# Inverse deviations by logarithm and exponential from one activation table set, instead of square root and reciprocal

## The chip, the cores and the metric

The kernel runs on one core of a Trainium2 chip. The metric is the device time in microseconds (us) of one execution. A core has TensorE (PE, with its weight loads PEld), VectorE (DVE), ScalarE (ACT), GpSimd (POOL) and SyncE (SP), each with its own program. They meet only at semaphores.

## The reference

`x` has 6250 rows of 256. The layer adds up a graph part, a mixer part and an expert part:

```
xn = layernorm(x)
x  = x + gat(xn, src, dst) + mixer(xn)
x  = x + experts(layernorm(x))

gat:     feat = h @ W; per edge e = leaky_relu(el[src] + er[dst]); softmax over the edges of a node;
         weighted sum of feat[src] into dst; out = h + elu(sum)        (206,250 edges, 4 heads)
mixer:   linear attention with phi(x) = x+1 or exp(x); x = layernorm(x + out, g1, b1);
         x = layernorm(x + relu(x @ W1) @ W2, g2, b2)
experts: a router picks 2 of 6 three-layer experts per row; softmax of the two; weighted sum
layernorm(v) = (v - mean) / sqrt(var + 1e-5)
```

The inverse deviation 1/sqrt(var + eps) is needed in four places: for `xn`, twice in the mixer and once ahead of the router.

## The kernel before

**Stages.** First the rows are normalised and multiplied by W ten times 625 rows at a time, and written to DRAM (`feat_d`). Then the edges run in 428 batches of 512. The keys and values of the mixer run beside the first 100 batches, and the rest of the mixer beside the others. Then the rows are normalised again and routed, ten groups of 625 rows; last come the experts and the output.

**An edge batch.** ScalarE makes the indices (`indices`, L782). GpSimd issues four indirect DMAs of 128 rows each (`gather`, L660) into one of four slots of `G`. A slot of batch n+4 is issued to only when the sums of batch n are done. VectorE reads the gathered rows (`exponents`, L1240 to L1246), ScalarE takes the exponential into `weights` (`edge_weights`, L800) and into `G` (L801), and VectorE multiplies the rows by `weights` (`messages`, L1253). TensorE turns one-hot matrices (L1804), looks up node values (L1817) and sums the messages by node (L1847), and VectorE adds each sum to `acc` (`add_sum`, L1226). L1847 of a batch waits for the L1226 that empties its bank.

**A mixer pass.** `two_passes` writes the order out by hand, the same for each engine: six edge batches to a pass, the steps of four neighbouring blocks of 125 rows between them. Between batches 2 and 3 of a pass ScalarE runs `hidden` (L902) and then `deviation`, one Sqrt (L884) over two columns of `zs`, one for the first norm of a block and one for the second norm of an older block. Its next work is batch 3: the copy `transposes_out` (L788), then `edge_weights` (L800). Behind batch 3 VectorE runs `reciprocals` (L1378) and `first_norm` (L1391, L1393). TensorE turns the result y (`norm_T`, L1928) behind its steps of `second_layer` (L1948), and then goes on with L1804 and L1847 of the next batch. The older block's scale is used one batch later (`result_scaled`, L1407). Passes 0 to 3 and the last ones are written out. The 46 between lie in a hardware loop of 23 rounds, two passes (12 batches) to a round.

**Other places.** `deviations` (L739) makes the first Sqrt of each 625 rows of the first stage, before any exponential is needed. In the routing `row_deviations` (L954) of group g+1 lies between two exponentials of group g, `router_exps` (L980) and `top_exps` (L985). VectorE inverts its result in `row_scales` (L1503), ahead of L1504 and, later, L1555.

**Tables.** ScalarE holds one set of activation tables at a time. No load is written in the program: the compiler puts one (ACT_TABLE_LOAD) ahead of each Sqrt that comes behind an Exp, and ahead of each Exp that comes behind a Sqrt.

Of the kernel before, what the change touches and what calls it, by code (L numbers as in the profile page):

```python
# [7 lines left out]
P = 125  # L8
WIDE = 112
NT = N // P  # L10
# [82 lines left out]
def mixer_batch(triple, half, s):  # L93

    n = half * PASS + s
    return KV_ROUNDS + triple * 3 + n // BODY, n % BODY


def active(i):

    return [b for b in range(DEPTH) if not isinstance(i, int) or 0 <= i - b < NT]
# [18 lines left out]
def past(engine, semaphore, value):  # L120

    if not isinstance(value, int) or value > 0:
        engine.wait_ge(semaphore, value)


def gps_layer(nc, x, src, dst, gW, attn_l, attn_r, gbias, Wq, bq, Wk, bk, Wv, bv, Wo, bo, W1, b1, W2, b2,
# [5 lines left out]
    ACT = mybir.ActivationFunctionType  # L132
# [14 lines left out]
    with ctx:  # L147
        def sb(name, shape, dt=fp32, where=ctx):
            return where.enter_context(nc.sbuf_tensor(name, shape, dt))

        def sem(name):
            return ctx.enter_context(nc.semaphore(name))
# [6 lines left out]
        eps = sb("eps", [128, 1])  # L159
# [88 lines left out]
        zs = sb("zs", [P, 64], fp32, mixer)  # L248
# [22 lines left out]
        mw = sb("mw", [P, 2, AU, 16, 8], fp32, routing)  # L271
# [110 lines left out]
        s_y = sem("s_y")  # L382
# [9 lines left out]
        s_sdm = sem("s_sdm")  # L392
        s_rs = sem("s_rs")
        s_o = sem("s_o")
# [13 lines left out]
        q_dev = sem("q_dev")  # L408
# [33 lines left out]
        def settle(engine):  # L442


            engine.sem_inc(s_turn, 1)
# [289 lines left out]
        def _(act):  # L735

            def deviations(i):
                act.wait_ge(s_mv, i + 1)
                act.activation(rstd[:, 0, :], mv[:, :, 1], ACT.Sqrt, bias=eps[0:P, :]).then_inc(s_sd, 1)  # L739
# [16 lines left out]
            def first_round(i, v, last=False):  # L756
                r = i * 2 + v
                block_T(i, v, 0)
                for u in range(AU):
# [6 lines left out]
                    if u == AU // 2 and not last:  # L766
# [3 lines left out]
                rows_dma(act, feat_d[ds(r * (AU * P), AU * P), :].rearrange("(u p) n -> p u n", p=P),  # L770
                         fe[:, v, :, :], s_fes[v])

            act.wait_ge(s_vconst, 1)
            deviations(0)
            with act.Fori(0, AR // 2 - 1) as i:
# [18 lines left out]
            def zero_sums(part):  # L794
                n = part.stop - part.start
                act.activation(acc[:, part], zero[0:P, 0:1].to_broadcast([P, n]), ACT.Copy).then_inc(s_az, 1)

            def edge_weights(n, bt):
# [2 lines left out]
                act.activation(G[:, bt * BATCH:(bt + 1) * BATCH, D:ROW], arg[:, 2 + bt % 2, :, :], ACT.Exp  # L801
                               ).then_inc(s_wd, 1)

            act.wait_ge(s_tf, CH)
            zero_sums(step_part)
            act.wait_ge(s_tc, CH)
# [71 lines left out]
            def deviation(i, blocks):  # L878

                if 1 in blocks:  # L880
                    act.wait_ge(s_mv1, i)
                if 3 in blocks:
                    act.wait_ge(s_mv2, i - 2)
                act.activation(zs[:, 20:22], zs[:, 17:20:2], ACT.Sqrt, bias=eps[0:P, :]).then_inc(s_sdm, 1)  # L884

            def norm_T(m):
                act.wait_ge(s_fy, m + 1)
# [63 lines left out]
            def row_deviations(g):  # L951
                v = g % 2
                act.wait_ge(q_row, 2 * g + 2)
                act.activation(mw[:, v, :, 1, 0:1], mw[:, v, :, 0, 1:2], ACT.Sqrt, bias=eps[0:P, :]).then_inc(q_dev, 1)  # L954

            def norm_rows(g):
                v = g % 2
# [103 lines left out]
        def _(dve):  # L1061
# [197 lines left out]
            def edges(k, bt, last=False, ends=False):  # L1259

                n = k * BODY + bt
                if bt % 2 == 0 and not ahead:
                    ahead[0] = packed(k * 2 + bt // 2)
                blocks = ahead[0] if bt % 2 == 0 else ahead.pop(0)
                sums = [(n, q, dve.snap(unpack(blocks, bt % 2 * SB + q) * ROW)) for q in range(SB)]
                more = not last or bt + 1 < BODY
                if more:
                    exponents(n + 1, (bt + 1) % BODY, k + 1 + (bt + 1) // BODY, (sums[:1], sums[1:]))
                else:
                    for q_b in sums:  # L1270
                        add_sum(*q_b)
                if not last or bt + 3 < BODY:

                    one_hots(n + 3, (bt + 3) % BODY)
                if bt % 2 == 1 and not ends:
                    ahead[0] = packed(k * 2 + bt // 2 + 1)
                if more:
                    messages(n + 1, (bt + 1) % BODY)
# [61 lines left out]
            def queries_low(m):  # L1340
                dve.wait_ge(s_qb, m + 1)
                dve.tensor_scalar(qe[:, :, :], qb[:, :, :], 0.0, None, ALU.min).then_inc(s_qm, 1)
# [22 lines left out]
            def moments(k, m, column, mean_var):  # L1365

                dve.wait_ge((s_res, s_r2)[k], m + 1)
                rch[k].start(m)
                rch[k](dve.bn_stats(zs[:, 32 + 8 * k:38 + 8 * k], res[:, k, :]))
                settle(dve)  # L1370
                dve.bn_aggr(zs[:, column:column + 2], zs[:, 32 + 8 * k:38 + 8 * k]).then_inc(mean_var, 1)
# [1 line left out]
            nln = Chain(dve, s_lch)  # L1373
            och = Chain(dve, s_och)

            def reciprocals(i):
                dve.wait_ge(s_sdm, i)
                dve.reciprocal(zs[:, 22:24], zs[:, 20:22]).then_inc(s_rs, 1)  # L1378
                dve.wait_ge(s_rs, i + 1)

            def first_residual(m):
                dve.wait_ge(s_po, m + 1)
                dve.wait_ge(s_xq, m + 1)
                dve.tensor_tensor(res[:, 0, :], bank[5][0:P, 0:D], xr[:, 1, :], ALU.add).then_inc(s_res, 1)
                moments(0, m, 16, s_mv1)
# [37 lines left out]
            def two_passes(triple):  # L1423

                for half in range(2):
                    i = triple * 2 + half
                    blocks = active(i)
                    edges(*mixer_batch(triple, half, 0))
                    if 0 in blocks:
                        queries_low(i)  # L1430
                    if 3 in blocks:
                        moments(1, i - 3, 18, s_mv2)
                    edges(*mixer_batch(triple, half, 1))
                    if 1 in blocks:
                        first_residual(i - 1)
                    edges(*mixer_batch(triple, half, 2))
                    if 0 in blocks:
                        queries_phi(i)
                    if 3 in blocks:
                        result_centred(i - 3)  # L1440
                    edges(*mixer_batch(triple, half, 3))
                    if 1 in blocks or 3 in blocks:
                        reciprocals(i)
                    if 1 in blocks:
                        first_norm(i - 1)
                    edges(*mixer_batch(triple, half, 4))
                    if 0 in blocks:
                        attention(i)
                    if 3 in blocks:
                        result_scaled(i - 3)  # L1450
                    edges(*mixer_batch(triple, half, 5), ends=half == 1)
                    if 3 in blocks:
                        result(i - 3)
                    if 2 in blocks:
                        second_residual(i - 2)

            for triple in range(2):
                two_passes(triple)
            with dve.Fori(2, NT // 2) as triple:
                two_passes(triple)  # L1460
# [9 lines left out]
            mc = Chain(dve, s_kch)  # L1470
# [10 lines left out]
            def rows_sum(g):  # L1481
                v = g % 2
                dve.wait_ge(q_ld[v], 32 * (g // 2 + 1))
                dve.wait_ge(q_dev, 2 * g + 1)
                mc(dve.scalar_tensor_tensor(out=mb[:, v, :, :], in0=me[:, :, :], scalar=1.0, in1=mb[:, v, :, :],
                                            op0=ALU.min, op1=ALU.add))
                rows_so_far = acc[:, g * AU * ROW:(g + 1) * AU * ROW].rearrange("p (u n) -> p u n", n=ROW)
                dve.scalar_tensor_tensor(out=rows_so_far[:, :, 0:D], in0=mg[:, :, :], scalar=0.0,
                                         in1=mb[:, v, :, :], op0=ALU.max, op1=ALU.add).then_inc(q_xf, 1)
                dve.wait_ge(q_xf, g + 1)  # L1490
                settle(dve)
                for u in range(AU):
                    mc.issue(dve.bn_stats(mw[:, v, u, 10, 0:6], rows_so_far[:, u, 0:D]))
                mc.wait()
                settle(dve)
                for u in range(AU):
                    last = dve.bn_aggr(mw[:, v, u, 0, 0:2], mw[:, v, u, 10, 0:6])
                last.then_inc(q_row, 1)

            def row_scales(g):  # L1500
                v = g % 2
                dve.wait_ge(q_dev, 2 * g + 2)
                mc(dve.reciprocal(mw[:, v, :, 1, 1:2], mw[:, v, :, 1, 0:1]))  # L1503
                dve.scalar_tensor_tensor(out=mw[:, v, :, 1, 5:6], in0=mw[:, v, :, 0, 0:1], scalar=-1.0,  # L1504
                                         in1=mw[:, v, :, 1, 1:2], op0=ALU.mult, op1=ALU.mult).then_inc(q_nb, 1)

# [633 lines left out]
```

## Time and profile before

| | |
|---|---|
| median of three runs | 3033.61 us (3030.69 to 3039.77) |
| the profiled execution | 3038.2 us |
| its span in the trace | 3036.4 us |
| mean granted TensorE clock | 0.907 of full speed |
| first stage | 0 to about 117 us |
| edges with keys and values | about 117 to 650 us |
| edges with mixer passes | about 650 to 2342 us |
| routing | about 2342 to 2560 us |

A profile row gives the line of the kernel, the engine, the operation, out<-in, and the busy time. What stands behind `<-` in brackets is what ended the idle time before the instruction. "issue" there means that the engine waited for nothing that the profile shows. The profiled execution is 1.8 us longer than its span and 4.6 us longer than the median.

### The profile page before, as it was taken

The numbers are of one execution on the slowest core, as the hardware profiler recorded it, in microseconds if no ns is written. First come the engines' busy times: TensorE is split into PE (matmuls) and PEld (weight loads), VectorE is DVE, ScalarE is ACT, GpSimd is POOL, SyncE is SP. The second block draws the span as 40 slices with busy tenths as digits, with TensorE's granted clock in tenths as the row PEclk, the third lists the DMA queues.
The fourth block names the chain that finished last, engine by engine and source line by source line (L and its number), as shares of the span: only waits on it lengthen the run. The fifth ranks groups of instructions, "written<-read, shape, count | busy, mean of one in ns | idle before, by whom it ended". The sixth has DMA issues, their size and how long they took to land.

```text
span 3036.4 us, 70222 instructions
## 1 busy us (share of the span) xinstructions
PE 2434.4 (80%) x17568; PEld 1967.2 (65%) x17569; DVE 2237.3 (74%) x6860; ACT 1447.3 (48%) x4126; POOL 2018.8 (66%) x2045
## 2 busy tenths in 40 slices
PE   6788888878888888888898888888886567899910
PEld 4566666667677777777777776777764455799910
DVE  6677777777777777777777777777776776677733
ACT  3433333335554544555455554545542443688821
POOL 1477777777777777777777777777776486333356
PEclk8998888889999999999999999999997688999965
DMA  7544444444444444444444444444443211566645
GB/s 180 173 127 123 124 138 137 125 114 113 127 116 124 115 119 117 116 121 119 123 116 117 123 117 121 114 116 122 112 118 99 65 54 34 167 189 188 187 131 144
DMA packets 228145, 378.51 MB, mean 125 GB/s; under 512 B 49639, under 2 KB 165815, under 8 KB 227963
## 3 DMA queue, kind: packets, MB, share of 16 engines
q0 software_dynamic: 92832, 257.12, 31.7%
q1 hardware_dynamic: 122031, 106.73, 11.8%
q10 hardware_dynamic: 13100, 12.90, 1.4%
q14 instruction: 149, 1.22, 0.1%
q8 instruction: 33, 0.54, 0.1%
HBM read 330.31 MB, written 46.27 MB: 124 GB/s over the span
## 4 chain that ended last, share of the span: by engine, by line
PE 45%; issue 20%; DVE 17%; POOL 6%; ACT 6%; DVEq 3%; DMA 2%; ACTq 1%; POOLq 0%; SPq 0%
PE bank L1847 14%; PE bank L2073 5%; POOL G L660 4%; PE bank L1941 4%; PE bank L2090 3%; DVE G L1253 3%; DVE acc L1226 2%; PE bank L1872 2%; PE bank L2036 2%; PE bank L1804 2%; POOL zy L723 2%; DVE S L1213 2%; PE bank L1948 2%; PE bank L1817 2%; ACT L800 2%
## 5 line engine op out<-in xcount | busy, mean ns | idle before, releaser
L660 POOL DMA_INDIRECT G<-feat_d,idx x1712 | 1635.4, 955 | 581.7 <-issue 498.7
L1847 PE MATMUL bank<-G,S 128*125 128x260 f32 x3424 | 952.1, 425 | 143.9 <-DVE acc L1226 138.7
L1847 PEld LDWEIGHTS bank<-G,S 128*125 128x125 f32 x3424 | 668.1, 206 | 276.7 <-DVE acc L1226 156.5
L788 ACT ACTIVATE ST<-bank 125x512 bf16<-125x512 bf16 x428 | 255.6, 597 | 938.0 <-PE bank L1804 928.1
L1253 DVE TENSOR_TENSOR G<-G,bank 128x1024 f32<-128x1024 f32 x428 | 520.7, 1217 | 134.0 <-ACT bank L800 113.9
L1226 DVE TENSOR_TENSOR acc<-bank,acc 125x260 f32 x858 | 366.0, 427 | 228.9 <-issue 154.6
L1213 DVE TENSOR_SCALAR S<-iota,dstt 128x125 bf16<-128x125 f32 x1712 | 388.0, 304 | 2.6 <-issue 2.4
L792 ACT ACTIVATE S<-S 128x500 f32<-128x500 bf16 x428 | 258.9, 605 | 0.2 <-issue 0.2
L1817 PEld LDWEIGHTS bank<-nodep,ST 125*128 125x128 bf16 x5136 | 204.5, 97 | 83.9 <-issue 18.5
L705 POOL DMA_INDIRECT rt<-f_d,pidx x108 | 110.7, 1025 | 190.7 <-DVE pidx L1655 170.4
L1817 PE MATMUL bank<-nodep,ST 125*128 x5136 | 207.6, 167 | 5.2 <-issue 4.1
L1804 PEld LDWEIGHTS bank<-ident,S 128*125 128x125 bf16 x1712 | 156.2, 143 | 75.3 <-issue 62.3
L1941 PE MATMUL bank<-yT,w 128*128 128x125 f32 x1600 | 203.2, 280 | 0.0
L693 POOL TENSOR_SCALAR hota<-col,over,toki 125x300 f32<-125x300 f32 x94 | 148.8, 1595 | 73.4 <-DVE over L1569 73.4
L1948 PE MATMUL bank<-w,hT 128*125 128x256 f32 x800 | 197.1, 389 | 0.0
L1804 PE MATMUL bank<-ident,S 128*125 128x128 bf16 x1712 | 182.5, 231 | 13.1 <-DVE G L1253 7.7
L1941 PEld LDWEIGHTS bank<-yT,w 128*128 128x128 f32 x1600 | 186.8, 192 | 0.0
L800 ACT ACTIVATE bank<-arg 128x16 f32<-128x16 f32 x428 | 79.1, 185 | 165.1 <-DVE arg L1246 163.3
L1948 PEld LDWEIGHTS bank<-w,hT 128*125 128x125 f32 x800 | 142.0, 187 | 16.9
L723 POOL DMA_INDIRECT zy<-y_d,place x100 | 94.6, 946 | 57.1 <-issue 30.2
L1240 DVE TENSOR_TENSOR arg<-G,bank 128x16 f32<-128x16 f32 x428 | 69.6, 163 | 65.8 <-DMA G<-feat_d,idx 65.7
L1879 PE MATMUL bank<-vb,kb 125*128 125x129 f32 x200 | 42.6, 344 | 93.0 <-DVE kb L1307 93.0
(276 smaller groups left out, 4029.3 us busy)
## 6 DMA issues: line engine op xcount, KB each, us to landing
wr<-in_L_ffn_expert_w SPq DMA_DIRECT2D x108, 256.0 KB, 3.0
G<-feat_d,idx POOLq DMA_INDIRECT x1712
y_d<-yo SPq DMA_DIRECT2D x54, 256.0 KB
xm<-xT_d SPq DMA_DIRECT2D x100, 125.0 KB
xT_d<-xT ACTq DMA_DIRECT2D x10, 625.0 KB, 5.0
feat_d<-fe ACTq DMA_DIRECT2D x10, 568.8 KB
xin<-in_x SPq DMA_DIRECT2D x10, 560.0 KB
xr<-in_x SPq DMA_DIRECT2D x50, 112.0 KB
```

What stands on the lines that cost most here:

```text
L660: pool.indirect_dma_start(G[:, j, :], None, feat_d, bass.IndirectOffsetOnAxis(ap=idx[:, j:j + 1], axis=0)).then_inc(s_g[bt], 16)
L723: pool.indirect_dma_start(zy[:, c, r, :], None, y_d, bass.IndirectOffsetOnAxis(ap=place2[:, m, r:r + 1], axis=0)).then_inc(s_g[c], 16)
L788: act.activation(ST[0:P, par, :], turned[0:P, 0:BATCH * TE], ACT.Copy).then_inc(s_ste, 1)
L792: act.activation(S[:, ring, :, :], S16[:, ring, :, :], ACT.Copy).then_inc(s_Sf, 1)
L1213: last = dve.tensor_scalar(S16[:, ring, j, :], iota[:, :], columns[:, j:j + 1], None, ALU.is_equal)
L1226: dve.tensor_tensor(acc[:, ds(at_sum, ROW)], bank[2 + q][0:P, 0:ROW], acc[:, ds(at_sum, ROW)], ALU.add).then_inc(s_acc, 1)
L1253: dve.tensor_tensor(features, features, weights.unsqueeze(3).to_broadcast([128, BATCH, H, HD]), ALU.mult).then_inc(s_msg, 1)
L1804: last = pe.transpose(turned[0:P, j * TE:(j + 1) * TE], S16[:, ring, j, :], ident16[:, :])
L1817: last = pe.matmul(bank[1][:, j * 2 * H:(j + 1) * 2 * H], ST[0:P, par, j * TE:(j + 1) * TE], nodep[:, part, ds(at_node, 2 * H)], start=(pa ...
L1847: done = pe.matmul(bank[2 + q][0:P, 0:ROW], S[:, bt, j, :], G[:, bt * BATCH + j, :], start=(u == 0), stop=(u == PAIR - 1))
L1941: last = pe.matmul(bank[6 + half][:, c4 * P:(c4 + 1) * P], w1[:, c, f:f + 128], yT[:, c, :], start=(c == 0), stop=(c == 1))
L1948: last = pe.matmul(bank[6][0:P, 0:D], hT[:, f, :], w2[:, f, :], start=(f == 0), stop=False)
```

## The change

Two table loads are written in the program, one set with the square root ahead of the first stage and one set with both logarithm and exponential behind it. In the mixer and in the routing the Sqrt becomes Ln(var + eps) followed by Exp(-0.5 * that), both on ScalarE. The Exp waits for its own engine's Ln, and the Ln waits for VectorE's last reads of the two result columns. VectorE's reciprocals at these two places go, and its waits count the added semaphore steps. The first stage keeps its Sqrt and reciprocal.

```diff
--- before.py
+++ after.py
@@ -770,6 +770,7 @@
                 rows_dma(act, feat_d[ds(r * (AU * P), AU * P), :].rearrange("(u p) n -> p u n", p=P),
                          fe[:, v, :, :], s_fes[v])
 
+            act.preload_act_table_set("sqrt_and_others")
             act.wait_ge(s_vconst, 1)
             deviations(0)
             with act.Fori(0, AR // 2 - 1) as i:
@@ -801,6 +802,7 @@
                 act.activation(G[:, bt * BATCH:(bt + 1) * BATCH, D:ROW], arg[:, 2 + bt % 2, :, :], ACT.Exp
                                ).then_inc(s_wd, 1)
 
+            act.preload_act_table_set("natural_log_exp_and_others")
             act.wait_ge(s_tf, CH)
             zero_sums(step_part)
             act.wait_ge(s_tc, CH)
@@ -881,7 +883,11 @@
                     act.wait_ge(s_mv1, i)
                 if 3 in blocks:
                     act.wait_ge(s_mv2, i - 2)
-                act.activation(zs[:, 20:22], zs[:, 17:20:2], ACT.Sqrt, bias=eps[0:P, :]).then_inc(s_sdm, 1)
+                past(act, s_y, min(i - 1, NT) if isinstance(i, int) else i - 1)
+                past(act, s_o, i - 3)
+                act.activation(zs[:, 20:22], zs[:, 17:20:2], ACT.Ln, bias=eps[0:P, :]).then_inc(s_sdm, 1)
+                act.wait_ge(s_sdm, i * 2 - 1)
+                act.activation(zs[:, 22:24], zs[:, 20:22], ACT.Exp, scale=-0.5).then_inc(s_sdm, 1)
 
             def norm_T(m):
                 act.wait_ge(s_fy, m + 1)
@@ -951,7 +957,9 @@
             def row_deviations(g):
                 v = g % 2
                 act.wait_ge(q_row, 2 * g + 2)
-                act.activation(mw[:, v, :, 1, 0:1], mw[:, v, :, 0, 1:2], ACT.Sqrt, bias=eps[0:P, :]).then_inc(q_dev, 1)
+                act.activation(mw[:, v, :, 1, 0:1], mw[:, v, :, 0, 1:2], ACT.Ln, bias=eps[0:P, :]).then_inc(q_dev, 1)
+                act.wait_ge(q_dev, 3 * g + 2)
+                act.activation(mw[:, v, :, 1, 1:2], mw[:, v, :, 1, 0:1], ACT.Exp, scale=-0.5).then_inc(q_dev, 1)
 
             def norm_rows(g):
                 v = g % 2
@@ -1373,11 +1381,6 @@
             nln = Chain(dve, s_lch)
             och = Chain(dve, s_och)
 
-            def reciprocals(i):
-                dve.wait_ge(s_sdm, i)
-                dve.reciprocal(zs[:, 22:24], zs[:, 20:22]).then_inc(s_rs, 1)
-                dve.wait_ge(s_rs, i + 1)
-
             def first_residual(m):
                 dve.wait_ge(s_po, m + 1)
                 dve.wait_ge(s_xq, m + 1)
@@ -1440,7 +1443,7 @@
                         result_centred(i - 3)
                     edges(*mixer_batch(triple, half, 3))
                     if 1 in blocks or 3 in blocks:
-                        reciprocals(i)
+                        dve.wait_ge(s_sdm, i * 2)
                     if 1 in blocks:
                         first_norm(i - 1)
                     edges(*mixer_batch(triple, half, 4))
@@ -1481,7 +1484,7 @@
             def rows_sum(g):
                 v = g % 2
                 dve.wait_ge(q_ld[v], 32 * (g // 2 + 1))
-                dve.wait_ge(q_dev, 2 * g + 1)
+                dve.wait_ge(q_dev, 3 * g + 1)
                 mc(dve.scalar_tensor_tensor(out=mb[:, v, :, :], in0=me[:, :, :], scalar=1.0, in1=mb[:, v, :, :],
                                             op0=ALU.min, op1=ALU.add))
                 rows_so_far = acc[:, g * AU * ROW:(g + 1) * AU * ROW].rearrange("p (u n) -> p u n", n=ROW)
@@ -1499,8 +1502,7 @@
 
             def row_scales(g):
                 v = g % 2
-                dve.wait_ge(q_dev, 2 * g + 2)
-                mc(dve.reciprocal(mw[:, v, :, 1, 1:2], mw[:, v, :, 1, 0:1]))
+                dve.wait_ge(q_dev, 3 * g + 3)
                 dve.scalar_tensor_tensor(out=mw[:, v, :, 1, 5:6], in0=mw[:, v, :, 0, 0:1], scalar=-1.0,
                                          in1=mw[:, v, :, 1, 1:2], op0=ALU.mult, op1=ALU.mult).then_inc(q_nb, 1)
```

## Rows read from the trace of the kernel before

**Rows 1.** The page: busy time by engine, and the costliest group of GpSimd

```profile
PE 2434.4 (80%) x17568; PEld 1967.2 (65%) x17569; DVE 2237.3 (74%) x6860; ACT 1447.3 (48%) x4126; POOL 2018.8 (66%) x2045
...
L660 POOL DMA_INDIRECT G<-feat_d,idx x1712 | 1635.4, 955 | 581.7 <-issue 498.7
```

**Rows 2.** Groups by line of ScalarE: busy us, mean ns, idle before

```profile
L800 ACT ACT_TABLE_LOAD x53 | 68.0, 1283 | 1.0
L884 ACT ACT_TABLE_LOAD x52 | 66.7, 1283 | 1.0
...
L884 ACT ACTIVATE zs<-zs,eps 125x2 f32<-125x2 f32 x52 | 15.4, 295 | 0.6
...
L954 ACT ACT_TABLE_LOAD x10 | 12.8, 1283 | 0.2
...
L985 ACT ACT_TABLE_LOAD x9 | 11.5, 1283 | 0.2
...
L985 ACT ACTIVATE mw<-mw 125x5 f32<-125x5 f32 x10 | 2.1, 213 | 2.4 <-DVE mw L1533 2.3
```

**Rows 3.** Timeline, first pass of a loop round: start us, us, engine, [idle before]

```profile
1654.75 1.28 ACT L884 ACT_TABLE_LOAD   x1
...
1657.35 1.28 ACT L800 ACT_TABLE_LOAD   x1
...
1658.86 1.22 DVE L1253 TENSOR_TENSOR G<-G,bank 128x1024 f32<-128x1024 f32 x1 [1.24 <-ACT bank L800]
...
1660.36 0.49 DVE L1391 SCALAR_TENSOR_TENSOR res<-res,zs,rows 125x256 f32<-125x256 f32 x1 [0.20 <-DVE zs L1378]
...
1661.42 0.43 PE L1928 MATMUL bank<-ident,y 125*128 125x125 f32 x2 [0.80 <-DVE y L1393]
...
1662.64 2.01 PE L1847 MATMUL bank<-G,S 128*125 128x260 f32 x8 [0.55 <-DVE acc L1226]
```

**Rows 4.** Timeline, the same place, second pass of the round before

```profile
1628.27 0.43 PE L1928 MATMUL bank<-ident,y 125*128 125x125 f32 x2 [0.64 <-DVE y L1393]
...
1629.47 2.01 PE L1847 MATMUL bank<-G,S 128*125 128x260 f32 x8 [0.55 <-DVE acc L1226]
```

**Rows 5.** Groups by line of GpSimd, 21 rounds of the loop

```profile
L660 POOL DMA_INDIRECT G<-feat_d,idx x1007 | 961.2, 955 | 359.5 <-issue 291.7 <-PE bank L1847 67.7
```

**Rows 6.** The same, four passes ahead of the first return of the loop

```profile
L660 POOL DMA_INDIRECT G<-feat_d,idx x96 | 92.1, 959 | 29.2 <-issue 27.1 <-PE bank L1847 2.1
```

**Rows 7.** Timeline ahead of the first return: a gather, and VectorE behind it

```profile
742.74 0.95 POOL L660 DMA_INDIRECT G<-feat_d,idx  x1 [0.30 <-PE bank L1847]
...
745.57 0.17 DVE L1240 TENSOR_TENSOR arg<-G,bank 128x16 f32<-128x16 f32 x1 [1.17 <-DMA G<-feat_d,idx]
```

**Rows 8.** Timeline around one return of the loop

```profile
1694.82 0.16 DVE L1240 TENSOR_TENSOR arg<-G,bank 128x16 f32<-128x16 f32 x1
1695.13 0.94 POOL L660 DMA_INDIRECT G<-feat_d,idx  x1 [0.30 <-issue]
...
1703.64 0.43 DVE L1226 TENSOR_TENSOR acc<-bank,acc 125x260 f32 x1 [4.30 <-issue]
...
1703.98 0.16 DVE L1240 TENSOR_TENSOR arg<-G,bank 128x16 f32<-128x16 f32 x1
...
1704.12 3.65 PE L1847 MATMUL bank<-G,S 128*125 128x260 f32 x8 [3.90 <-DVE acc L1226]
...
1708.68 0.94 POOL L660 DMA_INDIRECT G<-feat_d,idx  x1 [2.60 <-PE bank L1847]
```

**Rows 9.** Timeline of VectorE, longest and shortest of 22 returns

```profile
1076.95 0.43 DVE L1226 TENSOR_TENSOR acc<-bank,acc 125x260 f32 x1 [4.86 <-issue]
...
1453.97 0.43 DVE L1226 TENSOR_TENSOR acc<-bank,acc 125x260 f32 x1 [3.90 <-issue]
```

**Rows 10.** Timeline of the start: VectorE behind the first square root

```profile
16.49 0.19 DVE L1125 RECIPROCAL rstd<-rstd 125x5 f32<-125x5 f32 x1 [1.71 <-ACT rstd L739]
```

**Rows 11.** Timeline of the routing, one of its ten groups of rows

```profile
2423.50 0.19 DVE L1555 TENSOR_TENSOR rk<-bank,cbase 125x30 f32<-125x30 f32 x1 [0.78 <-PE bank L2027]
```

## The prediction

> **What bounds the kernel now.** I read the page first. No engine is busy throughout: TensorE is busy 80% of the span, VectorE 74%, GpSimd 66%, ScalarE 48% [rows 1]. GpSimd's share misleads, because the time between two gathers is not counted as busy. One gather takes 0.955 us, and its engine sits idle for 581.7 us over 1712 of them [rows 1]. So I took GpSimd's groups in two stretches of the mixer.
>
> In the four passes ahead of the first return of the hardware loop, 96 gathers take 92.1 us with 29.2 us idle, 1.264 us each [rows 6]. VectorE waits there for a gather to land [rows 7]. GpSimd sets the pace: 48 gathers, two passes, need 60.7 us.
>
> In 21 rounds of the loop, 1007 gathers take 961.2 + 359.5 = 1320.7 us, 62.9 us a round [rows 5]. At 1.264 us they would take 1272.4. So GpSimd loses 48.3 us, 2.3 us a round, to something else. Part of its idle time there is put down to the sums of TensorE, that is, to slots not yet free [rows 5].
>
> The timeline shows where. When the loop returns, VectorE stands still for 3.90 to 4.86 us with nothing that the profile shows to wait for [rows 9]; in the sampled one for 4.30 [rows 8]. TensorE waits 3.90 for VectorE, and its next sums take 3.65 us [rows 8] against 2.01 elsewhere [rows 3, 4]. GpSimd runs out of slots and waits 2.60 in place of its usual 0.30 [rows 8]. Between returns the engines behind GpSimd only make up lost time. So in the loop those engines are the bound, with GpSimd 2.3 us a round behind as the next one.
>
> **What the change removes.** ScalarE loads a table 53 + 52 times in the mixer, at 1.283 us each, and 10 + 9 times in the routing [rows 2].
>
> First, the mixer. The load ahead of Sqrt delays only Sqrt: it begins at 1654.75, and VectorE takes the result up after 1660 [rows 3]. The load back to Exp does hurt. It runs from 1657.35 to 1658.63, then comes the exponential, and VectorE, free since 1657.62, has waited 1.24 us for it when it multiplies at 1658.86 [rows 3]. The reciprocal costs VectorE more: the multiply ends at 1660.08 and L1391 begins at 1660.36, 0.28 later [rows 3]. Together VectorE is 1.5 us earlier with the change.
>
> TensorE can use only what it waits for. Behind this place it waits 0.80 us for y and 0.55 for the sum to leave its bank, 1.35 together [rows 3]; in the second pass of a round 0.64 and 0.55, 1.19 together [rows 4]. Both are below VectorE's 1.5, so both waits should go, and TensorE then runs without a gap to the return. I take 1.35 + 1.19 = 2.5 us a round for the chain behind GpSimd: 62.9 - 2.5 = 60.4.
>
> **What it adds.** One more activation of two columns and a wait for its own Ln. The trace has no Ln. Its price lies between that of the nearest small activation without a bias from memory, 0.213, and Sqrt's 0.295 [rows 2]; a dearer one is unlikely, and I take 0.295, as it keeps Sqrt's operands. For the Exp I take 0.213, and for the wait between them 0 to 0.2. That is 0.5 to 0.7 us in place of 1.28 + 0.295 = 1.58. If it were 2 us dearer it would still end before 1660, where VectorE takes it up [rows 3], and begin to push L788 and L800 only from about 1 us extra. The two added waits on VectorE's norms ask for steps one pass and more old, so they cost nothing. If they did block, `edge_weights` is queued behind them, and VectorE's multiply waits for that.
>
> **The ceiling.** 60.4 us a round is less than GpSimd's 60.7. So GpSimd becomes the bound, and of the 2.5 us a round at most 2.3 come out, 48 us in all.
>
> A little of its waiting stays at the returns, since the stall itself is not touched. The lag of VectorE behind the fourth gather of its batch tells how much. After the sampled return L1240 begins at 1703.98, and that gather ended at 1696.07: 7.9 us, with which GpSimd lost 2.60 - 0.30 = 2.3 [rows 8]. So it loses nothing up to a lag of about 5.6. L1240 of the batch before began 9.16 us earlier [rows 8], of which GpSimd uses 5.05 for four gathers, so the return adds 4.1. The least possible lag is what a landing takes, 745.57 - 743.69 = 1.9 [rows 7]. 1.9 + 4.1 = 6.0, 0.4 over the limit. With stalls of 3.90 and 4.86 instead of 4.30 that is 0 and 1.0. I take 0.5 a return, 22 returns, 11 us. The bounds are 0 (all 48 come out) and 2.3 (none do).
>
> **The sum for the loop**: 48 - 11 = 37 us. The passes ahead of and behind the loop are GpSimd's already: nothing.
>
> **Start.** The first load lies between the moments and the first reciprocal, where VectorE waits 1.71 us [rows 10]. The load by hand comes earlier, so up to 1.28 us go; part may be lost again to later loads of rows. I take 1. The load ahead of the first edge exponential moves off the path too, but gathers pace what follows: 0 to 1.3, I take 0.5.
>
> **Routing.** The loads lie between small steps of ScalarE, and the reciprocal before a point where VectorE waits 0.78 us for TensorE anyway [rows 11]. Nothing, or 0.1 more once, for the first group's Ln and Exp in front of everything.
>
> Sum: 37 + 1 + 0.5 = 38.5 us. On the profiled execution, 3038.2, that gives 2999.7; on the median, 3033.6, it gives 2995.
>
> **Two rules of the Trainium skill.** The load's price is 1.283 us here, and the next activation follows at once [rows 2, 3]. "ScalarE: Activation LUTs", section "What ACT_TABLE_LOAD costs", gives a drain of about 1.38 us on top, 2.66 us per switch. By that rule the change would free 1.4 us more a pass, but the trace does not show the drain, and GpSimd's pace would cap the sum at the same 48 us.
>
> Against the change speaks that GpSimd's 1.26 us a gather stays as it is [rows 6]. "DMA: Bandwidth & Descriptors", section "Latency and other measured facts", puts about 1 us on a DMA that GpSimd issues, for the emission of its descriptors; the trace agrees, with 0.955 [rows 1]. By that rule no work saved on ScalarE shortens a stretch where GpSimd already sets the pace.
>
> **Rivals.**
> (B) GpSimd's waits vanish wholly, because the lag before a return falls to its least and the stalls turn out shorter. For it: the shortest stall would already leave nothing [rows 9]. It gives 48 + 1.5 = 49 us or more, 2984, and stands for all below 2988. Chance 0.13.
> (C) Only part arrives. The waits of TensorE are refilled by the next thing late (the copy on ScalarE, the attention steps), or GpSimd's waits at the returns stay nearer to 1.3. At half, 18 us, it gives 3015; it stands for 3006 to 3024. For it: 60.4 against 60.7 leaves little room, and a stall at the top of its range would still cost GpSimd 1.0. Chance 0.20.
> (D) Nothing comes out: the loads stay, since something still asks for the other set, or the slots hold GpSimd as before. Against it: Ln and Exp are one set by the change, and VectorE's wait of 1.24 names ScalarE. It gives 3033. Chance 0.07.
> (E) Slower. VectorE's stall at the return depends on its program, which gets shorter by an instruction or two a pass, and on when it arrives. If the stall grew from about 4.4 us by more than the 2.5 saved, to 7 or more, the round would be longer. At 8 us it costs 1.1 us more a round, 24 us over 22 returns, 3058. Against it: 22 returns agree within 1 us [rows 9]. Chance 0.04.
>
> **How the numbers follow.** My forecast, 2988 to 3006, has 0.56, with 2995 in it. Two in ten may be left out: the lower part of B (0.04), the upper part of C (0.05), D and E (0.11). That gives 2982 to 3015. A measurement of this kernel tells about 0.3% (9 us) from no change. Faster by more: 0.56 + 0.13 + 0.20 = 0.89. Within: 0.07. Slower: 0.04.
>
> **What would show it.** Two table loads in the whole trace. L1253 behind L884 with no wait of 1.2 us. TensorE's L1928 with no wait for y. VectorE's L1240 waiting for gathers inside the loop, as ahead of it [rows 7], where the sampled ones have no wait [rows 8]. The idle time ahead of GpSimd's gathers down from 359.5 to about 322 us in 21 rounds, and a round at about 61.2 us. Wrong would be: rounds still above 62.5, a longer stall at the return, or L1240 still never waiting, which would mean that the chain behind GpSimd keeps the bound.

## The result and the profile after

The changed kernel takes 2992.63 us (median of four runs, 2988.16 to 2998.48) against 3036.69 for the kernel before (four runs): a ratio of 0.9863, 95% interval 0.9846 to 0.988, or 44 us less. (The median of 3033.61 given above was that of the first three of the four.) In two later sets of runs the ratio was 0.9851 and 0.9852. The forecast was 38.5 us less. The profiled execution's span is 2986.4 us, 50.0 below the 3036.4 of before.

The page of the changed kernel answers to [rows 1]. In it and below, the same instructions carry line numbers a little higher than before.

```profile
PE 2443.9 (82%) x17568; PEld 1974.2 (66%) x17569; DVE 2232.0 (75%) x6798; ACT 1287.0 (43%) x4064; POOL 2015.5 (67%) x2045
...
L660 POOL DMA_INDIRECT G<-feat_d,idx x1712 | 1634.5, 955 | 536.3 <-issue 502.8
```

GpSimd's idle time ahead of its gathers is 536.3 us where it was 581.7, and each gather still takes 0.955. The groups of ScalarE answer to [rows 2]:

```profile
L888 ACT ACTIVATE zs<-zs,eps 125x2 f32<-125x2 f32 x52 | 15.7, 302 | 0.0
...
L890 ACT ACTIVATE zs<-zs 125x2 f32<-125x2 f32 x52 | 10.6, 204 | 1.7
...
L773 ACT ACT_TABLE_LOAD x1 | 1.3, 1283 | 0.8 <-PEq L2128 0.8
L805 ACT ACT_TABLE_LOAD x1 | 1.3, 1283 | 1.2 <-issue 1.2
```

Two loads are left in the whole trace. In the mixer each deviation is one activation of 0.302 us with a bias from memory, the Ln, and one of 0.204, the Exp. The next view is the timeline of the first pass of a loop round, the place of [rows 3].

```profile
1688.22 0.30 ACT L888 ACTIVATE zs<-zs,eps 125x2 f32<-125x2 f32 x1
...
1688.55 0.20 ACT L890 ACTIVATE zs<-zs 125x2 f32<-125x2 f32 x1
...
1691.49 1.22 DVE L1261 TENSOR_TENSOR G<-G,bank 128x1024 f32<-128x1024 f32 x1 [0.30 <-issue]
...
1692.63 0.48 DVE L1394 SCALAR_TENSOR_TENSOR res<-res,zs,rows 125x256 f32<-125x256 f32 x1
...
1694.07 0.38 PE L1930 MATMUL bank<-ident,y 125*128 125x125 f32 x2
...
1694.89 2.01 PE L1849 MATMUL bank<-G,S 128*125 128x260 f32 x8 [0.20 <-DVE acc L1234]
```

From the start of Ln to the end of Exp 0.53 us pass, where load and Sqrt took 1.58. The wait of the Exp for its own Ln is 0.03 of that. L1261 is the multiply that had waited 1.24 us for ScalarE. It now waits 0.30, and not for ScalarE. TensorE's L1930, which had waited 0.80 us for y, has no wait in the row, and L1849 waits 0.20 instead of 0.55. The waits of 21 rounds show the same in sum (engine and line <- what they waited for: us, times, longest). First the kernel before:

```profile
DVE G L1253 <- ACT bank L800: 75.9, 89, 2.0
...
PEld bank L1928 <- DVE y L1393: 47.3, 42, 1.3
PE bank L1928 <- DVE y L1393: 30.4, 42, 0.9
```

Then the changed kernel:

```profile
DVE arg L1248 <- DMA G<-feat_d,idx: 29.0, 53, 1.3
...
DVE G L1261 <- ACT bank L801: 24.9, 42, 1.5
...
PEld bank L1930 <- DVE y L1396: 2.0, 5, 0.5
```

VectorE's multiply still waits for ScalarE at some places, but 24.9 us instead of 75.9. TensorE's matmuls no longer wait for y, and its weight loads waited 2.0 us instead of 47.3. VectorE now waits 29.0 us for gathers inside the loop, where the kernel before has no such wait in these rounds. The groups of GpSimd over the same batches as [rows 5], one gather more, say what that is worth:

```profile
L660 POOL DMA_INDIRECT G<-feat_d,idx x1008 | 960.9, 953 | 309.8 <-issue 290.6 <-PE bank L1849 19.2
```

960.9 + 309.8 = 1270.7 us, 60.5 a round instead of 62.9. The same 1008 gathers took 1322.0 us before (by the same view from one gather earlier), so the loop gave 51.3 of the span's 50.0 us. What is left, 1.3 us the other way, is spread over stages that differ by more than that from one execution to the next: the first gather began at 117.2 us before, and in thirteen other profiled executions, of both kernels and their variants, at 115.0 to 121.9.

The timeline around a return of the loop answers to [rows 8]:

```profile
1669.19 0.94 POOL L660 DMA_INDIRECT G<-feat_d,idx  x1 [0.30 <-issue]
...
1674.87 0.43 DVE L1234 TENSOR_TENSOR acc<-bank,acc 125x260 f32 x1 [4.03 <-issue]
1675.22 0.16 DVE L1248 TENSOR_TENSOR arg<-G,bank 128x16 f32<-128x16 f32 x1
...
1675.36 2.72 PE L1849 MATMUL bank<-G,S 128*125 128x260 f32 x8 [3.41 <-DVE acc L1234]
...
1680.43 0.95 POOL L660 DMA_INDIRECT G<-feat_d,idx  x1 [0.30 <-issue]
```

The stall is still there, 4.03 us in this row. But L1248 begins 1675.22 - 1670.13 = 5.1 us behind the gathers of its batch, not 7.9. The sums end at 1678.08, and the gather that used to wait for them, at 1680.43, has its usual 0.30. All 22 returns of this trace are like that: VectorE is 1.8 to 1.9 us behind the gathers ahead of the return and 4.7 to 5.4 after it. In the kernel before it was 2.4 to 4.4 ahead of it and 6.3 to 9.0 after.

At the start, VectorE waits 0.43 us where [rows 10] had 1.71, and its reciprocal begins at 15.74 instead of 16.49:

```profile
15.74 0.19 DVE L1133 RECIPROCAL rstd<-rstd 125x5 f32<-125x5 f32 x1 [0.43 <-ACT rstd L739]
```

In the routing the wait behind the dropped reciprocal is still TensorE's, 10.9 us over ten groups, the place of [rows 11]:

```profile
L1557 DVE TENSOR_TENSOR rk<-bank,cbase x10: 189/190/192, 2333.8 to 2519.5; 125x30 f32<-125x30 f32 x10
...
  PE bank L2029: 10.9, 10
```

### The profile page after: what moved, and what is told of

Read it like the earlier page. It is cut to its first block, busy times and chain, and to the rows that moved or that the text cites. A ratio compares the mean times of both kernels' runs of the same rounds, so it can differ in the third digit from the quotient of the medians.

```text
span 2986.4 us, 70240 instructions
## 1 busy us (share of the span) xinstructions
PE 2443.9 (82%) x17568; PEld 1974.2 (66%) x17569; DVE 2232.0 (75%) x6798; ACT 1287.0 (43%) x4064; POOL 2015.5 (67%) x2045
## 4 chain that ended last, share of the span: by engine, by line
PE 42%; issue 20%; POOL 13%; DVE 13%; DMA 6%; ACT 3%; DVEq 2%; ACTq 1%; POOLq 0%; SPq 0%
PE bank L1849 14%; POOL G L660 11%; PE bank L2075 5%; DMA G<-feat_d,idx 4%; PE bank L2092 3%; PE bank L1943 3%; PE bank L1874 2%; PE bank L2038 2%; POOL zy L723 2%; DVE S L1221 2%; PE bank L1806 2%; DVE G L1261 1%; DVE acc L1234 1%; PE bank L1881 1%; PE bank L1761 1%
## 5 line engine op out<-in xcount | busy, mean ns | idle before, releaser
L660 POOL DMA_INDIRECT G<-feat_d,idx x1712 | 1634.5, 955 | 536.3 <-issue 502.8
L1849 PE MATMUL bank<-G,S 128*125 128x260 f32 x3424 | 966.4, 429 | 118.8 <-DVE acc L1234 108.1
L1849 PEld LDWEIGHTS bank<-G,S 128*125 128x125 f32 x3424 | 670.8, 207 | 255.6 <-DVE acc L1234 125.5
L1261 DVE TENSOR_TENSOR G<-G,bank 128x1024 f32<-128x1024 f32 x428 | 520.3, 1216 | 78.1 <-ACT bank L801 51.8
L1819 PE MATMUL bank<-nodep,ST 125*128 x5136 | 216.2, 168 | 6.7 <-issue 4.5
L1248 DVE TENSOR_TENSOR arg<-G,bank 128x16 f32<-128x16 f32 x428 | 69.8, 163 | 97.5 <-DMA G<-feat_d,idx 97.0
```

Of the source, the lines that this page charges most:

```text
L660: pool.indirect_dma_start(G[:, j, :], None, feat_d, bass.IndirectOffsetOnAxis(ap=idx[:, j:j + 1], axis=0)).then_inc(s_g[bt], 16)
L1261: dve.tensor_tensor(features, features, weights.unsqueeze(3).to_broadcast([128, BATCH, H, HD]), ALU.mult).then_inc(s_msg, 1)
L1819: last = pe.matmul(bank[1][:, j * 2 * H:(j + 1) * 2 * H], ST[0:P, par, j * TE:(j + 1) * TE], nodep[:, part, ds(at_node, 2 * H)], start=(pa ...
L1849: done = pe.matmul(bank[2 + q][0:P, 0:ROW], S[:, bt, j, :], G[:, bt * BATCH + j, :], start=(u == 0), stop=(u == PAIR - 1))
```

## The experiments

Every time below is set beside runs of the kernel before on the same chip. The rows of GpSimd are those of the 1008 gathers of 21 rounds of the loop; busy plus idle, divided by 21, is the length of a round.

### 1. The changed kernel again

No edit; the base for experiments 2 to 4.

> The changed kernel once more, as the base for the others of this chip. Theory A (the chain behind GpSimd lost its table wait, and GpSimd is the bound now): about 44 us below the kernel before, 60.5 us a round of the loop, VectorE waiting for gathers in each round. Also open here: the stretch with keys and values, where the first trace of the changed kernel was about 4 us later than before at the same gather. If that belongs to the change it shows again.

2995.44 us against 3040.93, ratio 0.9851 (0.9831 to 0.9871). A round took 60.6 us and VectorE again waited for gathers. The first gather of batch 100, where the keys and values end, came at 633.0 us, and in the other variants of the changed kernel at 625.2 to 630.4, against 625.3 before. From the first gather of all to that one the first trace of the changed kernel took 512.0 us and the kernel before 508.1. But the changed kernel also took 508.8 (experiment 11), and the kernel before, in experiment 7, 512.0, so these 4 us are scatter between executions and not the change.

### 2. A load ahead of the exponential

```diff
                     transposes_out(n + 2, bt % 2)
+                if reload:
+                    act.preload_act_table_set("natural_log_exp_and_others")
                 if not last or bt + 1 < BODY:
                     edge_weights(n + 1, (bt + 1) % BODY)
```

`reload` is set for the batch behind each deviation, and nowhere else.

> The changed kernel with one table load put back a pass, where VectorE waited for it: between the copy L789 and the exponential of the batch behind the deviation. It loads the set that is already there, so it costs only its time. Theory A: nearly the whole gain goes; VectorE waits 1.0 to 1.2 us there again, and the chain behind GpSimd needs about 60.1 + 2 x 1.1 = 62.3 us a round against GpSimd's 60.5: 40 us slower than the changed kernel, less what the missing reciprocal still saves, so 25 to 40. Rival B (any load costs the same, since ScalarE is simply busier): the same as the load ahead of Ln costs. Rival C (the gain came from the dropped reciprocals and not from the loads): no more than 10 us slower.

3022.19 us, ratio 0.9936 (0.992 to 0.9953): 27 us slower than experiment 1. GpSimd's group, and two waits of the loop:

```profile
L660 POOL DMA_INDIRECT G<-feat_d,idx x1008 | 961.3, 954 | 342.0 <-issue 290.1 <-PE bank L1851 52.0
```

```profile
DVE G L1263 <- ACT bank L801: 76.4, 98, 2.0
...
PE bank L1932 <- DVE y L1398: 18.9, 42, 0.5
```

A round is 62.1 us. VectorE's wait for the exponential is back at 76.4 us, what the kernel before had (75.9), from 24.9 in the changed kernel. GpSimd's waits on TensorE's sums rise from 19.2 to 52.0 us, and TensorE waits 18.9 us for y in 42 passes, 0.45 a pass. Theory A was right, at the low end of its 25 to 40.

### 3. A load ahead of Ln

```diff
             def deviation(i, blocks):
+                act.preload_act_table_set("natural_log_exp_and_others")
                 if 1 in blocks:
                     act.wait_ge(s_mv1, i)
```

> The changed kernel with one table load put back a pass, ahead of the Ln. Theory A: VectorE takes the deviation up over 3 us after it is ready, and ScalarE has idle time in front of its next copy, so within 4 us of the changed kernel. Rival B (any load costs the same): as much as the load ahead of the exponential, half of the gain or more.

2990.58 us, ratio 0.985 (0.982 to 0.9881), not slower than experiment 1. The timeline of one pass:

```profile
1686.73 1.28 ACT L882 ACT_TABLE_LOAD   x1
...
1688.03 0.29 ACT L889 ACTIVATE zs<-zs,eps 125x2 f32<-125x2 f32 x1
...
1689.86 1.22 DVE L1262 TENSOR_TENSOR G<-G,bank 128x1024 f32<-128x1024 f32 x1 [0.24 <-issue]
```

The load takes its 1.28 us, the Ln comes late, and the multiply L1262 still does not wait for ScalarE. A round is 60.5 us, as without the load. So 52 loads cost 27 us at one place and nothing that shows at the other, three activations earlier in the same program. Rival B is out.

### 4. The reciprocals kept

```diff
-                past(act, s_y, min(i - 1, NT) if isinstance(i, int) else i - 1)
-                past(act, s_o, i - 3)
...
-                act.activation(zs[:, 22:24], zs[:, 20:22], ACT.Exp, scale=-0.5).then_inc(s_sdm, 1)
+                act.activation(zs[:, 20:22], zs[:, 20:22], ACT.Exp, scale=0.5).then_inc(s_sdm, 1)
...
-                        dve.wait_ge(s_sdm, i * 2)
+                        reciprocals(i)
```

`reciprocals` is that of the kernel before. The Ln's waits for VectorE's reads go too, since VectorE writes those columns again.

> The changed kernel, but in the mixer the exponential gives the deviation (scale +0.5) and VectorE inverts it as before; no loads come back. Theory A: VectorE is 0.28 us later a pass, which TensorE mostly does not feel and GpSimd's pace covers: 0 to 5 us slower than the changed kernel. Rival C (the reciprocals carry the gain): 20 us or more slower.

2999.72 us, ratio 0.9863 (0.9847 to 0.988): 4 us slower than experiment 1, with overlapping intervals.

```profile
L660 POOL DMA_INDIRECT G<-feat_d,idx x1008 | 963.4, 956 | 318.8 <-issue 290.3 <-PE bank L1852 28.5
```

```profile
DVE arg L1246 <- DMA G<-feat_d,idx: 5.9, 15, 0.6
```

A round is 61.1 us, 0.4 more than in experiment 1, and VectorE waits only 5.9 us for gathers in 21 rounds. The chain behind GpSimd is nearly the bound again.

### 5 and 6. GpSimd made slower, in both kernels

```diff
                 pool.wait_ge(s_idx[bt], k + 1)
+                past(pool, s_lag, k * BODY + bt)
                 settle(pool)
+                pool.memset(lag[:, :], 0.0).then_inc(s_lag, 1)
                 for j in range(bt * BATCH, (bt + 1) * BATCH):
```

> The changed kernel with one memset of a spare tile on GpSimd ahead of each batch's four gathers, some 0.2 us, 2.4 us a round. Nothing waits for the tile. Theory A (GpSimd is the bound after the change): all of it arrives, 12 x 0.2 a round in the mixer, so 45 to 65 us over the 322 batches of the mixer part, more with the 100 batches before. If the changed kernel still had another bound, less than 20 us.

> The kernel before with the same memset on GpSimd. Theory A (there GpSimd had 2.3 us a round to spare in the loop): the loop takes up nearly all of it, so the 22 rounds grow by 0.3 to 1.0 us each, against 2.4 in the changed kernel, and the difference between the two kernels shrinks from 44 us to 15 or less. If GpSimd's waits at the returns had not been spare time, the loop grows by the full 2.4 us a round and the 44 us stay.

The changed kernel became 3016.45 us, ratio 0.9926 (0.9904 to 0.9947), some 22 us slower than the changed kernel's 0.985 would be on this chip. The kernel before became 3039.45 against 3039.43 without the edit, ratio 1.0005 (0.9994 to 1.0017), not slower at all. The changed kernel's groups first, then those of the kernel before:

```profile
L664 POOL DMA_INDIRECT G<-feat_d,idx x1008 | 961.5, 954 | 273.3 <-issue 236.1 <-POOL lag L662 19.6 <-PE bank L1853 17.6
L662 POOL MEMSET lag<- 128x128 f32 x252 | 56.8, 225 | 0.0
```

```profile
L664 POOL DMA_INDIRECT G<-feat_d,idx x1008 | 962.6, 955 | 281.4 <-issue 261.4 <-PE bank L1851 19.2 <-POOL lag L662 0.8
L662 POOL MEMSET lag<- 128x128 f32 x252 | 57.3, 227 | 9.5 <-PE bank L1851 8.8 <-issue 0.4
```

The memset takes 0.226 us, but it replaces the first 0.3 us of idle time ahead of a gather in part, so a round of the changed kernel grew only from 60.6 to 61.5 us. The size that I expected, 2.4 us a round, was wrong for that reason, and 22 us lies close to the 20 that I had set as the mark of another bound. What decides is where the time went. GpSimd's waits for TensorE's sums did not grow in the changed kernel (17.6 us against 19.2), and VectorE waits for gathers more than before the edit (29.0):

```profile
DVE arg L1252 <- DMA G<-feat_d,idx: 41.0, 70, 1.5
```

In the kernel before the memsets come out of spare time: GpSimd's waits for the sums, 67.7 us without the edit, are 19.2 + 8.8 = 28.0 with it. So the same edit costs the changed kernel 22 us and the kernel before nothing. GpSimd is the bound now and was not before.

The zero is a sum of two parts, though. Ahead of and behind the 21 rounds the gathers of this trace took 10.8 us longer than in the trace without the edit, 7.2 of it in passes of the mixer, where GpSimd sets the pace in the kernel before too. The 21 rounds took 12 us less (62.4 us each against 62.9). The stalls at the returns averaged 4.0 us instead of 4.4, which is most of that. Whether the edit shortened the stalls or this execution happened to have short ones was not tested.

### 7 and 8. Half as many returns of VectorE's loop, in both kernels

```diff
-            with dve.Fori(2, NT // 2) as triple:
-                two_passes(triple)
-            for triple in range(NT // 2, TRIPLES):
+            with dve.Fori(1, NT // 4) as pair:
+                two_passes(pair * 2)
+                two_passes(pair * 2 + 1)
+            for triple in range(NT // 4 * 2, TRIPLES):
                 two_passes(triple)
```

This makes 11 rounds on VectorE, with 10 returns in place of 22.

> The kernel before with VectorE's mixer loop made of four passes a round instead of two: 11 returns instead of 23 rounds of them, the program of the other engines as it was. Theory A (in the kernel before, the stall at each return makes the chain behind GpSimd the bound): the chain needs 62.85 - 4.4 = 58.5 us in a stretch of two passes without a return, so GpSimd catches up there; about half or more of its 48 us of waits goes, 25 to 45 us faster than the kernel before. If a longer program stalls elsewhere instead, no gain.

> The changed kernel with the same four passes a round on VectorE. Theory A: the return no longer costs GpSimd anything (it loses 2 to 5 us over all of them), so within 5 us of the changed kernel. If the stall at the return still set the round, 20 us or more faster.

The kernel before became 2995.54 us, ratio 0.9856 (0.983 to 0.9881), 44 us faster with every table load in place. The changed kernel became 2988.07, ratio 0.9836 (0.9813 to 0.9858). That is the fastest of all, by some 5 us on the changed kernel, though the intervals overlap. The kernel before with half the returns, then the changed kernel with them:

```profile
L660 POOL DMA_INDIRECT G<-feat_d,idx x1008 | 962.1, 954 | 311.0 <-issue 289.2 <-PE bank L1848 21.9
```

```profile
L660 POOL DMA_INDIRECT G<-feat_d,idx x1008 | 960.4, 953 | 307.1 <-issue 290.6 <-PE bank L1850 16.4
```

Two passes take 60.6 and 60.4 us. Two edits that have nothing in common bring the mixer to the same pace, and together they bring hardly more, 3 us in 21 rounds. That is what GpSimd as the next bound looks like.

### 9, 11 and 12. The routing as before

```diff
+                act.preload_act_table_set("sqrt_and_others")
                 act.wait_ge(q_row, 2 * g + 2)
-                act.activation(mw[:, v, :, 1, 0:1], mw[:, v, :, 0, 1:2], ACT.Ln, bias=eps[0:P, :]).then_inc(q_dev, 1)
-                act.wait_ge(q_dev, 3 * g + 2)
-                act.activation(mw[:, v, :, 1, 1:2], mw[:, v, :, 1, 0:1], ACT.Exp, scale=-0.5).then_inc(q_dev, 1)
+                act.activation(mw[:, v, :, 1, 0:1], mw[:, v, :, 0, 1:2], ACT.Sqrt, bias=eps[0:P, :]).then_inc(q_dev, 1)
+                act.preload_act_table_set("natural_log_exp_and_others")
...
-                dve.wait_ge(q_dev, 3 * g + 3)
+                dve.wait_ge(q_dev, 2 * g + 2)
+                mc(dve.reciprocal(mw[:, v, :, 1, 1:2], mw[:, v, :, 1, 0:1]))
```

> The changed kernel with the routing put back: Sqrt, a load ahead of it and one behind it for each of the ten groups, and VectorE's reciprocal. Theory A: all of it lies beside other work, so within 3 us of the changed kernel. If the routing had its share of the gain (20 loads at 1.28 us), up to 25 us slower.

3001.73 us, ratio 0.9887 (0.9862 to 0.9912). That is a little above the 0.9851 to 0.9863 of the changed kernel, with overlapping intervals, and so not decided. It was run again (experiment 12) beside the changed kernel (experiment 11) on one chip.

> The changed kernel on the same chip as the next one, in more runs. Theory A: 60.5 to 60.7 us a round, 40 to 48 us below the kernel before.

> The changed kernel with the routing as before, a second time: its first runs gave a ratio of 0.989 to the kernel before where the changed kernel had 0.985 and 0.986 on other chips, though the routing itself was within 1 us in its trace. Theory A (the routing's loads are covered): on one chip the two differ by less than 4 us. If the routing had a share after all: 5 to 10 us slower than the changed kernel.

2996.34 us with the routing as before, 2995.74 for the changed kernel, both against 3039.61: ratios 0.986 (0.9836 to 0.9884) and 0.9852 (0.9834 to 0.9869). The routing's twenty loads cost nothing that can be measured; the intervals leave room for a few us.

### 10. The load and the reciprocals together

The edits of experiments 2 and 4 in one kernel.

> The changed kernel with both suspected costs back in the mixer at once: the load ahead of the exponential and VectorE's reciprocals. The load ahead of Ln stays out. Alone the load gave 62.0 us a round and the reciprocals 61.0, against 60.5 to 60.6 with neither and 62.85 before. Theory A: together they are the whole gain, so 62.6 to 63.0 us a round and a time within 6 us of the kernel before. If something else in the change (the load ahead of Sqrt, a shorter stall at the return for its own reasons) carried a part, the round stays at 62.3 or less.

3045.38 us against 3037.1, ratio 1.0035 (1.0021 to 1.0049).

```profile
L660 POOL DMA_INDIRECT G<-feat_d,idx x1008 | 963.7, 956 | 363.9 <-issue 289.1 <-PE bank L1854 74.9
```

A round takes 63.2 us, so the two are the whole gain. It is 8 us slower than the kernel before, 2 us more than I expected at most. In the 21 rounds VectorE waits 80.6 us for the exponential, 4.7 more than the kernel before, and the rounds take 5.6 us more; why it waits longer was not tested.

## Why the prediction was right, and where its sizes were off

**GpSimd as the ceiling.** Right: experiments 5 and 6 show that it was not the bound and is now, and 7 and 8 that another way up ends at nearly the same round, 60.4 to 60.6 us.

**The two loads.** Right: the one ahead of Exp is worth 27 us (experiment 2), the one ahead of Sqrt nothing (experiment 3). In the kernel before, where each load does switch the set, the load of [rows 3] ends at 1658.63 and the exponential behind it begins at once:

```profile
1658.64 0.19 ACT L800 ACTIVATE bank<-arg 128x16 f32<-128x16 f32 x1
```

The drain of 1.38 us that the Trainium skill adds for every switch to a different set ("ScalarE: Activation LUTs", section "What ACT_TABLE_LOAD costs") does not show there.

**TensorE's waits.** Right for y: those waits went, 2.0 us left in 42 passes, and VectorE waits for gathers instead. Whether the chain behind GpSimd came down to just the 60.4 us a round that I took is not shown, since GpSimd's own pace now hides it.

**The reciprocals.** Their size was not priced by itself. I took 1.35 and 1.19 us of TensorE's waits for both edits together. With the load gone and the reciprocals kept, the ceiling hides most of them: 4 us. With the load in place (experiment 10 against 2) they are worth 1327.6 - 1303.3 = 24.3 us in 21 rounds, 0.58 a pass, twice the 0.28 that I read at VectorE. A second wait of VectorE accounts for much of the rest. The moments of a norm are two instructions, and the second (L1371 before) waits for the first. In the three traces with reciprocals in the mixer that wait is 15.5 to 15.6 us in 21 rounds, in experiments 1 and 2 it is about 7. Here are experiments 10 and 2:

```profile
DVE zs L1379 <- DVE zs L1377: 15.6, 50, 0.5
```

```profile
DVE zs L1381 <- DVE zs L1379: 6.9, 45, 0.2
```

The difference of that wait is 8.7 us of the 24.3, 0.28 in each of 42 passes is 11.8, and the stalls at the returns, 4.5 us on average against 4.25, are some 5. That the parts add up is an accounting; why the reciprocals lengthen that wait was not tested. The load in turn, with the reciprocals in place, is worth 1327.6 - 1282.2 = 45.4 us, nearly twice as much. Against the kernel before, the load's removal alone gave 41 us (experiment 4) and the reciprocals' alone 19 (experiment 2). That is 60 us for parts whose whole is 44 to 45, since GpSimd's pace ends the gain after 2.4 us a round.

**What stays at the returns.** This term was mis-sized. I left 0.5 us a return, 11 us. In the first trace of the changed kernel the loop came down to 1270.7 us, even 3.4 below the 1274.1 that 1008 gathers take at the pace of [rows 6]: nothing stayed. I had let the return add 4.1 us to VectorE's lag, as in the kernel before. At the 22 returns of that trace the lag went from 1.9 us to 5.0 on average, 3.1 more, where my limit of 5.6 would do no harm. Two things made it less than the 6.0 that I had worked out. The stalls were shorter, 3.9 us on average and 4.2 at most against 4.4 and 4.9 before, which is a part of rival B. And the return added less than its own stall. A likely reason is that, when VectorE has just waited for a gather, TensorE has finished what it would otherwise still be behind with, but this was not tested.

It is not so in every execution. The profiled one of experiment 12 had rounds of 61.1 us. Its groups, and one of its longer stalls with the gather behind it:

```profile
L660 POOL DMA_INDIRECT G<-feat_d,idx x1008 | 959.9, 952 | 322.2 <-issue 289.8 <-PE bank L1850 32.5
```

```profile
1139.21 0.43 DVE L1234 TENSOR_TENSOR acc<-bank,acc 125x260 f32 x1 [5.04 <-issue]
...
1144.42 0.95 POOL L660 DMA_INDIRECT G<-feat_d,idx  x1 [1.70 <-PE bank L1850]
```

There GpSimd loses 12 us more than in the first trace. Its 22 stalls average 4.4 us, as before the change. Within this one trace their length decides. At the eight stalls of 4.88 to 5.11 us the lag rises from 1.9 to between 6.6 and 6.9, and the gather 5.2 us later waits 1.47 to 1.77. At two of 4.5 and 4.7 it waits 1.26 and 1.07. At the twelve of 3.64 to 4.22 it has its usual 0.30. So the limit of 5.6 held, and a stall of 5 us does leave what I had reckoned for the longest. The first four runs of the changed kernel gave 2988 us twice, 2997 and 2998; that this too is the stalls' length is likely, but only one of these runs has a trace.

**Start and routing.** VectorE's first reciprocal is 0.75 us earlier, of 1 forecast, and it is lost in the scatter of the first stage. The 0.5 us at the first edge batch could not be told apart either. The routing gave nothing, as forecast (experiments 9 and 12).

**The sum.** 38.5 us forecast, 44.1 measured on the medians. The sum was made on the profiled execution, and there the two are 3038.2 - 2988.2 = 50.0 us apart: 11.5 more than forecast. The loop gave 51.3 instead of 37: 11 are the returns, and 3.4 are gathers that came a little faster than the pace of [rows 6]. The 1.5 us of the start did not show. That the forecast of 2995 lies within 3 us of the measured median of 2992.6 is in part luck: the profiled execution before was 4.6 us longer than the median that I subtracted from, and the changed kernel's median is 4.4 us longer than its profiled execution. Both took away from the miss of 11.5.

## What to carry to other kernels

Price a table load by where it stands in the program: ask who waits for the instruction behind it, and what that engine did meanwhile. Before adding up savings, find the next bound in a stretch where it already rules; here one pace, about 60.5 us a round, capped the change, the halved returns and both together. When a second engine is that close, slow it a little in both kernels, and read from the waits, not from the time alone, who had time to spare.

## What the runs showed that I had not expected

Halving the returns of one engine's loop, with the body of VectorE's loop twice as long, was worth as much as the whole change: 44 us for 12 stalls fewer, of some 4.4 us each. The stall's length varies from one execution of the same kind of program to the next, 3.9 us on average in the first changed trace, 4.0 in the slowed kernel before and 4.4 in experiment 12. What sets it was not found.
